# The first expert chunk of the last stage, run inside the last causal step

### What is the reference?

```python
x = x + _L1_attn_ref(_layernorm(x), w_qkv, w_proj)      # causal softmax attention
x = x + 0.5 * _L1_ffn_ref(_layernorm(x), router_w, Wg, Wu, Wd, Sg, Su, Sd, shared_gate_w)

# _L1_ffn_ref: 16 experts of width 64, top 2 of them, and a shared expert of width 256
probs = softmax(x @ router_w.T); top_w, top_i = top_k(probs, 2); top_w /= sum(top_w)
for each expert e:
    acc += dense_w[:, e] * ((silu(x @ Wg[e]) * (x @ Wu[e])) @ Wd[e])
out = acc + sigmoid(x @ shared_gate_w) * ((silu(x @ Sg) * (x @ Su)) @ Sd)
```

### Which lines change?

The ten units of chunk 20 run in blocks 0 to 9 of the last causal step, one in each block, right after the sums. They use one bank each for gate and up, and a third as the accumulator. ScalarE computes tanh(gate/2) in place of Silu, after the third of a block's four exponentials; VectorE makes `(tanh + 1) * gate`, then `0.5 * up * that`, then the product with the router's weights. A unit's down matmuls and the next unit's products follow in the block after. The transposes, the split, the router and the weights of chunk 20 move from the last step to the sixth and seventh; those of chunk 21 take their old places in the last step. The last stage starts with chunk 21; its first two gate and up products stand among the last transposes of the causal stage.

```diff
-        put(engine, 7, 2, "ln", 20)
-    put("pe", 7, 4, "route", 20)
...
+    for L, turned, halved, logits, choice, mixed, spread in (
+            (20, (5, 9), (5, 10), (5, 11), (6, 0), (6, 2), (6, 4)),
+            (21, (7, 2), (7, 2), (7, 4), (7, 5), (7, 6), (7, 9))):
+        for engine in ("pe", "act"):
+            put(engine, *turned, "ln", L)
+        put("dve", *halved, "ln", L)
+        put("pe", *logits, "route", L)
+        for engine in ("dve", "act"):
+            put(engine, *choice, "route", L)
+        put("dve", *mixed, "weigh", L)
+        for engine in ("pe", "act"):
+            put(engine, *spread, "weights", L)
...
+        EARLY_GATE, EARLY_ACC, EARLY_UP = bank[4], bank[5], bank[6]
...
 # ScalarE
+            def early_gate(u):
+                m = NC * NU + u
+                act.wait_ge(gate_full, m + 1)
+                if u >= 2:
+                    act.wait_ge(hm_ready, m - 1)
+                act.activation(early_t[:, u % 2, :], EARLY_GATE[:, :], ACT.Tanh, scale=0.5).then_inc(sg_ready, 1)
...
                                 act.activation(pb[:, blk % 2, h, 0:w], s_bank(n)[:, 0:w], ACT.Exp,
                                                scale=SCALE).then_inc(p_ready, 1)
+                                if s == STEPS - 1 and k < NU and i == 2:
+                                    early_gate(k)
...
 # VectorE
+            def early_unit(u):
+                m = NC * NU + u
+                dve.wait_ge(sg_ready, m + 1)
...
+                link(dve.scalar_tensor_tensor(out=early_g[:, :], in0=early_t[:, u % 2, :], scalar=1.0, in1=EARLY_GATE[:, :],
+                                              op0=ALU.add, op1=ALU.mult))
+                dve.wait_ge(up_full, m + 1)
+                link(dve.scalar_tensor_tensor(out=early_s[:, :], in0=EARLY_UP[:, :], scalar=0.5, in1=early_g[:, :],
+                                              op0=ALU.mult, op1=ALU.mult))
...
+                dve.tensor_tensor(early_h[u % 2], early_s[:, :], gb[:, m % 4, :], ALU.mult).then_inc(hm_ready, 1)
...
+                moments(22)
                 yout(STEPS - 1, 1)
+                norm(22)
                 update(4 * CAUSAL + 3, 1.0, T)
-                moments(22)
+                update(4 * MOE1, 0.5, EARLY_ACC)
+                moments(23)
...
 # TensorE
+            def early_down(u):
+                m = NC * NU + u
+                pe.wait_ge(hm_ready, m + 1)
+                for t in range(CT):
+                    ins = pe.matmul(EARLY_ACC[:, t * P:(t + 1) * P], early_h[u % 2][:, t * P:(t + 1) * P], dw[:, u, :],
+                                    start=(u == 0 and t == 0), stop=(u == NU - 1), skip_group_check=True)
+                ins.then_inc(down_done, 1)
+
+            def early_unit(k):
+                if 1 <= k <= NU:
+                    early_down(k - 1)
+                if k < NU:
...
+                        pe.wait_ge(hm_ready, NC * NU + k)
+                    products(EARLY_GATE, EARLY_UP, 0, k)
...
                             if kind == "sums" and now and s * NBLK + k >= 1:
                                 sums(s * NBLK + k - 1)
+                            if kind == "sums" and s == STEPS - 1:
+                                early_unit(k)
...
                 sums(STEPS * NBLK - 1)
+                gate_up(MOE1, NU)
                 yout(STEPS - 1, 1)
+                gate_up(MOE1, NU + 1)
                 final(1, 1)
                 project_out(1, 1)
```

More of the change, by code:

```diff
@@ L123, in schedule @@
         put("dve", 4, k + 2, "norm", L)
-    for engine in ("pe", "act", "dve"):
-        put(engine, 7, 2, "ln", 20)
-    put("pe", 7, 4, "route", 20)
[L127 to L131, removed]
+    for L, turned, halved, logits, choice, mixed, spread in (
[10 more added lines that the diff above has]
+            put(engine, *spread, "weights", L)
     return at
@@ L234, in macaron @@
         ytok = work[:, o:o + TB * D].rearrange("p (t d) -> p t d", t=TB); o += TB * D
+        early_h1 = work[:, o:o + CW]
         ra = work[:, o:o + 2 * D].rearrange("p (h d) -> p h d", d=HD); o += 2 * D
@@ L260, in macaron @@
         kza = sb("kza", [P, 4, 2, CW], F32R)
+        early_t, early_g = sb("early_t", [P, 2, CW]), sb("early_g", [P, CW])
+        early_s = early_g
+        early_h = (work[:, CW:2 * CW], early_h1)
         gb = kt[:, G:G + 2, :].bitcast(F32).rearrange("p g (a n) -> p (g a) n", a=2)
@@ L746, in moe @@
                 r0 = 4 if p == MOE1 else 0
-                for n in range(NC * NU):
+                for n in range(NU if p == MOE1 else 0, NC * NU):
                     c, u = divmod(n, NU)
@@ L842, in causal @@
                             if todo[0] == "route":
-                                route(4)
+                                route(todo[1] - 16)
                             if todo[0] == "weights":
-                                weights(4)
+                                weights(todo[1] - 16)
                 yraw(STEPS - 1, 1)
@@ L1126, in moe @@
                         .then_inc(hm_ready, 1)
-                    if u == 1 and c > 0:
+                    if u == 1 and c > 0 and L != 21:
                         update(L - 1, 0.5)
@@ L1210, in drains @@
                     if todo[0] == "route":
-                        route(4)
+                        route(todo[1] - 16)
                     if todo[0] == "weigh":
-                        weigh(4)
+                        weigh(todo[1] - 16)
+            def early_unit(u):
+                m = NC * NU + u
+                dve.wait_ge(sg_ready, m + 1)
+                if u == 0:
+                    dve.wait_ge(kz_ready[STEPS - 1], 2 * GH)
+                link(dve.scalar_tensor_tensor(out=early_g[:, :], in0=early_t[:, u % 2, :], scalar=1.0, in1=EARLY_GATE[:, :],
[3 more added lines that the diff above has]
+                                              op0=ALU.mult, op1=ALU.mult))
+                if u >= 2:
+                    dve.wait_ge(down_done, 2 * NC * FB + m - 1)
+                dve.wait_ge(gb_loaded[m % 4], 32 * (m // 4 + 1))
+                dve.tensor_tensor(early_h[u % 2], early_s[:, :], gb[:, m % 4, :], ALU.mult).then_inc(hm_ready, 1)
             def negate(s, half):
@@ L1267, in causal @@
                             drains(s, k)
+                        if s == STEPS - 1 and k < NU:
+                            early_unit(k)
                         for todo in HOOKS.get(("dve", s, k), []):
@@ L1474, in weights, with products, gate_up @@
                 ins.then_inc(cw_full, 1)
+            def products(gate, up, c, u):
+                f = slice(u * P, (u + 1) * P)
+                mm3(gate[:, :], gh[:, f], gl[:, f], uh[:, tok(c)], ul[:, tok(c)]).then_inc(gate_full, 1)
+                mm3(up[:, :], vh[:, f], vl[:, f], uh[:, tok(c)], ul[:, tok(c)]).then_inc(up_full, 1)
+            def gate_up(p, n):
+                c, u = divmod(n, NU)
+                m = n + (NC * NU if p == MOE1 else 0)
+                if u == 0:
+                    pe.wait_ge(split_ready, 4 * p + c + 1)
+                if p == MOE1 and n == NU:
+                    pe.wait_ge(p_ready, STEPS * NBLK * GH)
+                if p == MOE1 and n == NU + 2:
+                    pe.wait_ge(x_ready, 4 * MOE1 + 1)
+                if p == MOE1 and n < NU + 3:
+                    pe.wait_ge(hm_ready, NC * NU + NU)
+                elif n >= 3:
+                    pe.wait_ge(hm_ready, m - 2)
+                products(bank[1 + m % 3], bank[4 + m % 3], c, u)
+            def early_down(u):
[9 more added lines that the diff above has]
+                if k < NU:
+                    if k == 0:
+                        pe.wait_ge(split_ready, 4 * MOE1 + 1)
+                        pe.wait_ge(a_free, STEPS * NBLK * GH)
+                    else:
+                        pe.wait_ge(hm_ready, NC * NU + k)
+                    products(EARLY_GATE, EARLY_UP, 0, k)
             def moe(p):
@@ L1478, in moe @@
                 m0 = NC * NU if p == MOE1 else 0
[L1479 to L1483, removed]
+                n0 = NU if p == MOE1 else 0
                 if p == MOE0:
@@ L1487, in moe @@
                     pe.wait_ge(dw_loaded, 16)
[L1489 to L1504, removed]
+                if p == MOE0:
+                    gate_up(p, 0)
+                    gate_up(p, 1)
+                gate_up(p, n0 + 2)
+                for n in range(n0, NC * NU + 2):
                     if n < NC * NU:
@@ L1510, in moe @@
                             tiles(n, " first")
-                        if n >= 3:
-                            gate_up(n)
+                        if n >= n0 + 3:
+                            gate_up(p, n)
                         if u == 1 and L + 1 < 24 and L + 1 != 16:
@@ L1520, in moe @@
                             weights(r0 + c + 1)
-                    if n >= 2:
+                    if n >= n0 + 2:
                         c, u = divmod(n - 2, NU)
@@ L1709, in causal @@
                             if todo[0] == "route":
```

(6 more changed lines are left out.)

### What does the profiler show before the change?

One profiled execution on the slowest core, in us unless ns is written; L12 is line 12 of the kernel. 1 busy time (PEld: TensorE's weight loads), 2 busy tenths in 40 slices (PEclk: granted clock), 3 DMA queues, 4 the chain that ended last, 5 costly groups with the idle time before them and its releaser, 6 DMA issues. The chain is left out here.

```text
span 664.6 us, 12384 instructions
## 1 busy us (share of the span) xinstructions
PE 595.8 (90%) x4284; PEld 417.6 (63%) x4284; DVE 486.5 (73%) x1503; ACT 345.5 (52%) x711; POOL 177.6 (27%) x340
## 2 busy tenths in 40 slices
PE   1886778889999977999999999998999998999997
PEld 1775667778877865664545454544444545888887
DVE  5589885787777767878787888779888422876764
ACT  3845336423224462567777777665777774323321
POOL 7663446320013544641414121113120000000000
PEclk9999869999989997559999999998999997999999
DMA  8000000043232210000000000000000002234332
GB/s 293 3 0 1 1 0 1 4 138 119 91 103 81 82 33 0 1 1 1 1 1 3 1 2 1 2 0 1 2 1 1 1 1 66 88 122 127 111 120 76
DMA packets 18669, 27.98 MB, mean 42 GB/s; under 512 B 2984, under 2 KB 7208, under 8 KB 18608
## 3 DMA queue, kind: packets, MB, share of 16 engines
q1 hardware_dynamic: 17888, 25.85, 12.3%
q10 hardware_dynamic: 720, 1.34, 0.7%
HBM read 25.85 MB, written 1.33 MB: 41 GB/s over the span
## 5 line engine op out<-in xcount | busy, mean ns | idle before, releaser
L825 ACT ACTIVATE arena<-bank 128x512 f32<-128x512 f32 (+3 forms) x384 | 166.2, 496 | 68.1 <-PE bank L1652 47.5
L1674 PE MATMUL bank<-kza,qta 64*128 64x512 f32 (+3 forms) x384 | 138.9, 450 | 7.1 <-DVE work L1198 3.5
L1195 DVE CUSTOM_DVE_ANT_0 bank<-bank,mask_qk 128x512 f32<-128x512 f32 (+3 forms) x256 | 119.4, 519 | 31.5 <-PE bank L1674 31.3
L1640 PE MATMUL bank<-qtb,kza 64*128 64x512 f32 (+3 forms) x384 | 133.0, 414 | 4.3 <-ACT arena L825 1.9
L1674 PEld LDWEIGHTS bank<-kza,qta 64*128 64x128 f32 x384 | 65.6, 203 | 80.3 <-DVE work L1195 42.9
L755 ACT ACTIVATE work<-bank 128x512 f32<-128x512 f32 x80 | 47.8, 597 | 113.3 <-PE bank L1318 113.3
L1198 DVE TENSOR_REDUCE work<-bank 128x1 f32<-128x512 f32 x128 | 80.3, 684 | 15.6 <-PE bank L1674 15.6
L1121 DVE TENSOR_TENSOR work<-work,bank 128x512 f32<-128x512 f32 x80 | 54.8, 685 | 47.9 <-PE bank L1318 43.4
L1528 PE MATMUL bank<-dw,work 128*128 128x128 f32 x640 | 85.3, 278 | 0.6 <-DVE work L1125 0.6
L1528 PEld LDWEIGHTS bank<-dw,work 128*128 128x128 f32 x640 | 81.8, 193 | 4.8 <-issue 0.8
L1640 PEld LDWEIGHTS bank<-qtb,kza 64*128 64x128 f32 x384 | 64.6, 189 | 28.7 <-ACT arena L825 17.0
(11 more groups left out here) (184 smaller groups left out, 1065.5 us busy)
## 6 DMA issues: line engine op xcount, KB each, us to landing
kt<-cw_rows SPq DMA_DIRECT2D x160, 128.0 KB, 2.9
x<-x_in SPq DMA_DIRECT2D x4, 256.0 KB, 7.4
y_out<-x SPq DMA_DIRECT2D x4, 256.0 KB, 3.3
arena<-gw_in SPq DMA_DIRECT2D x1, 640.0 KB, 9.6
arena<-uw_in SPq DMA_DIRECT2D x1, 640.0 KB, 8.7
dw<-dw_in SPq DMA_DIRECT2D x1, 640.0 KB, 9.6
work<-q_in SPq DMA_DIRECT2D x2, 256.0 KB, 8.1
arena<-const_in ACTq DMA_DIRECT2D x1, 400.0 KB, 6.8
```

The lines of the kernel that those rows point to most:

```text
L825: act.activation(pb[:, blk % 2, h, 0:w], s_bank(n)[:, 0:w], ACT.Exp, scale=SCALE).then_inc(p_ready, 1)
L1195: ins = dve.tensor_tensor_reduce(out=src, in0=src, in1=mask_qk[:, CW - w:], scale=1.0, scalar=-3e38, op0=ALU.add, op1=ALU.max, accum_out=dst)
L1640: ins = pe.matmul(s_bank(n)[:, 0:w], kz(s, h, j // CT)[pair(h), j % CT * P:(j % CT + 1) * P], qtb[pair(h), s % 2, (c + 1) * CW - w:(c + 1) ...
L1674: pe.matmul(a_bank(n)[:, 0:w], qta[pair(h), slot(b, g), i * P:(i + 1) * P], kz(s, h, half)[pair(h), 0:w], start=True, stop=True).then_inc( ...
```

### How fast was the old version?

| | |
|---|---|
| median of 3 runs | 671.18 us |
| the profiled execution's own time | 666.39 us |
| its span in the profile | 664.6 us |
| TensorE matmuls busy | 595.8 us, 90% of the span |
| VectorE busy | 486.5 us, 73% |
| ScalarE busy | 345.5 us, 52% |
| GpSimd busy | 177.6 us, 27% |
| mean granted TensorE clock | 0.945 of full |

### What did the forecast say?

TensorE was taken to bound the kernel at both ends of the change. The last step's +18 or +19, preparation's +1.5 and the last stage's -25, -3, -2, +1 and +1.5 gave -7 us: 664 us, 8 in 10 between 653 and 675.

### Faster or slower?

New time over old: 1.0102, so slower.

The kernel got slower: 676.49 us median (669.34 to 685.25, 34 executions) against 671.46 us (662.47 to 687.02, 34 executions). The ratio is 1.0102, with a 95% interval of 1.0075 to 1.013. That is inside 2%, as forecast, but on the other side of no change, and 1.5 us above the stated range.

A forecast was written before the change was run, and what follows sets the result against it.

The forecast's parts named there:

- TensorE bounds the last stage at 25 us a chunk: Last stage: each chunk of ten expert units takes 25 us with TensorE full, 2.5 us a unit.
- 25 us of real TensorE work in 33 us: Last causal step: an estimate from widths and durations of TensorE's real work, the slack being what the change can recover.
- Ten blocks of 4.9 us and two that take 3.5 us together, +18 or +19: Last causal step with the units: 52 us with the start, +18 or +19 over 33.
- the chain of tanh and VectorE passes: Between a unit's up and down products: three VectorE passes and hand-overs, some 2.3 us, covered in wide blocks, not narrow.
- The stated way to the other side: ScalarE's fourth exponential behind a tanh awaiting a gate product: 2 us a block more, about 685 us; over 2% slower: 0.08.
- -25 - 3 - 2 + 1 + 1.5: Last stage and tail: one chunk -25, two units hidden -3, slow clock -2, longer tail +1, wait for updates +1.5.
- the wait for two updates: Last stage: a wait before the third product, adding 1.5 us.
- Preparation moved to earlier steps, +1.5: Earlier causal steps take the norm, router and weights of the first chunk: +1.5 us.
- the slow start of the last stage: First products after the tail cost 0.63 us, later 0.39; the last stage loses 2 us of slow clock.

### Why was the prediction wrong?

The forecast was a gain of 7 us. Measured was a loss: 676.49 us against 671.46, ratio 1.0102 (1.0075 to 1.013). The main cause is that TensorE had nothing to give in the last causal step at the place where the units were put, so ten units cost there what they saved in the last stage: in the profiled pair the last step grew by 25.3 us and everything behind it shrank by 26.9. The moved preparation (about 3.3 us) and more time at the lower clock (about 3 us) came on top and made the loss.

- **That TensorE bounds the last stage at 25 us a chunk: right.** A later chunk still takes 25.00 us.
- **"25 us of real TensorE work in 33 us": this step failed.** The prediction worked the real work in the last causal step out from the widths of its blocks and found 8 us free. The rows that it read showed only 0.35 us of waiting in a wide block of 2.7 us, and no row showed the 8; it counted 2.0 us and hooks as a block's own work, where the ten blocks took 2.78 us on average. In the first ten blocks of that step the profile has TensorE without a matmul for 1.9 of 27.8 us. The test is direct. Six matmuls a block, added to the kernel before with no chain around them, lengthened the ten blocks from 27.8 to 43.6 us, 1.58 us for each six, and the kernel to 684.95 us (ratio 1.0205, 1.0158 to 1.0253). What idle time there is, 0.35 to 0.46 us ahead of the fourth score, stayed when work was added, because the added work stands elsewhere in TensorE's list.
- **Ten blocks of 4.9 us and two that take 3.5 us together, +18 or +19: too small.** It was 52.0 us and 5.6 us, 57.6 together, for 32.3 before, so +25.3. A unit takes 2.48 us of TensorE's time in a block; ten make 24.8. The prediction had 2.3 us, and let the supposed slack take part of it: 18 or 19 us of growth for ten units of 2.3.
- **That the chain of tanh and VectorE passes sets the narrow blocks: at most 0.5 us in all showed of it.** With one of the three passes left out the ten blocks took 51.5 us for 52.0. With three of four down matmuls left out, 6.6 us of TensorE work, they took 45.9.
- **The stated way to the other side, a fourth exponential behind a waiting tanh, 2 us a block: did not happen.** The kernel lost by another way, one that the prediction did not name.
- **What the last stage and the tail give back, -25 - 3 - 2 + 1 + 1.5 = -27.5: right as a sum.** It was -26.9. Of the single terms the traces show the chunk (25.00 us) and the wait for two updates (1.38 us).
- **Preparation moved to earlier steps, +1.5: too small.** Moved alone it gave a ratio of 1.0075 (1.0034 to 1.0116). At full clock the block with the router's logits takes 4.08 us (read in the kernel with one VectorE pass left out), 2.05 us over before: 1.62 for twelve such matmuls, and 0.36 of it a wait for row maxima, which VectorE now takes after it has split the chunk. The norm's transposes and split add 0.3 in the two blocks ahead, and blocks 2 to 5 of the seventh step grew by 0.9 us with the move alone. Together that is about 3.3 us.
- **The clock was left out, beyond the slow start of the last stage.** In the changed kernel's trace a half-clock stretch of 20.5 us begins at the moved logits, and the seventh step takes 37.6 us for 31.3. Over the executions compared the changed kernel spends 11.6 us more at the lower clock (89.3 us for 77.7), worth 3.0 us at the fitted 0.26 us per us. The other 3.5 us of the 6.5 us between the means are there at equal clock.

The sum at equal clock, as an estimate from the traces: +25.3 in the last step, -26.9 behind it, about 1.8 us of that from 4.6 us less of lower clock there (at 0.4, as the steps show), and +3.3 for the preparation, so about +3.5 us. The executions show 3.5 us, or 2.6 with the slowest of them counted in.

What stays open is why the clock fell there. In all four kernels with the logits at the end of the sixth step (the change, the change with three down matmuls or one VectorE pass left out, and the move alone) it fell during them or 1.5 us after; with the logits put into a wide block of the seventh step it fell again 1.0 us into them, for 6.8 us. But twelve equally narrow matmuls on constant weights, added in the same place to the kernel before, brought no fall in the one trace taken. So the logits by themselves did not always bring it. One difference was not tried: in all five kernels that fell, TensorE had just waited 0.36 us (0.78 in the wide block) for another engine, and ahead of the added matmuls it had not. Nor is it shown that the moved work raised the time at the lower clock: with the added matmuls that was 88.2 us, and with the logits in the wide block 77.5, for 77.7 before. The trace does not show idleness as the cause of the length: in the 20.5 us at half clock TensorE had matmuls for 20.11, and in the 2.40 us ahead for 1.89:

```profile
493.10:495.50 2.40, 1.89 (x23) 1.25 (x22) 2.19 (x12) 1.03 (x5) 0.00 (x0) 1.00 0.00 0
495.50:516.00 20.50, 20.11 (x128) 11.36 (x127) 11.60 (x59) 8.74 (x22) 3.76 (x10) 0.50 0.00 1
```

The Trainium skill, in "TensorE: Matmul & The Clock Gate", section "What's actually happening", says that the lower clock is the default and that activity releases it. By that rule a stretch this full of matmuls should have been released sooner; here the measurement differs.

### What carries over to other kernels?

Before work is moved into a stage to fill it, add bare work of the same engine there, with no waits on either side, at the place where the work would stand, and see whether the stage grows: one run shows whether there is slack that it can use. A gap in an engine's in-order list is filled only by work that stands at the gap, so its total is not what moved work can recover. And where an engine is full on both sides of a move, the move gains only what the seams between the stages give, here 1.6 us in the profiled pair and by the estimate above nearly nothing at equal clock, and a dearer place for its preparation uses that up.

### What did the runs show of the hardware?

- A kernel's time followed its time at the lower TensorE clock at 0.26 us per us over the 92 executions of the fit (0.32 with the slowest in), where work that took half as long at full clock would give 0.5. Inside causal steps the traces gave 0.31 to 0.45: with the whole change the seventh step grew by 6.3 us, 0.9 of it preparation, with 17.5 us at half clock (0.31); the third step grew by 3.1 us with 6.8 us (0.45); and the first block of the seventh step took 3.81 us at half clock and 2.41 at full.
- Six products of 512 columns took 1.56 us from start to start in a block and 1.58 us of added length; twelve matmuls of only 18 columns, as many as a router takes, lengthened theirs by 1.62 us.
- The granted clock fell and stayed at half for 20.5 us in which TensorE was without a matmul for 0.4 us.
